# Value sums of causal attention in batches of four key steps, with six buffers of exponentials

**Profiler page.** The page is one execution under the profiler, slowest core; times in us unless marked ns, Lnnn a source line. Parts: engine busy times, 40 slices in busy tenths (PEclk is TensorE's granted clock), DMA queues, the critical chain, the costliest instruction groups (busy, mean ns, idle before and its releaser), DMA issues.

```text
span 393.2 us, 6714 instructions
## 1 busy us (share of the span) xinstructions
PE 371.8 (95%) x2234; PEld 254.0 (65%) x2234; DVE 302.9 (77%) x900; ACT 229.3 (58%) x451; POOL 125.5 (32%) x173
## 2 busy tenths in 40 slices
PE   8998999999999999999999999999889899999995
PEld 7666587655665665655665665663445588888884
DVE  2869999987987997997898897893004368999955
ACT  4966344775775775775775685685765836443100
POOL 8577757113203303303303303383493200000000
PEclk9999999999999999999999999999979999999999
DMA  7152540632621521530530648000000000000003
GB/s 214 28 100 37 94 68 4 100 63 36 97 36 30 91 47 24 90 56 12 95 62 5 96 75 319 0 3 4 2 0 3 0 3 0 0 3 0 3 0 107
DMA packets 12907, 19.70 MB, mean 50 GB/s; under 512 B 5492, under 2 KB 8564, under 8 KB 12872
## 3 DMA queue, kind: packets, MB, share of 16 engines
q1 hardware_dynamic: 10328, 18.18, 23.0%
q0 software_dynamic: 1536, 1.07, 1.6%
q10 hardware_dynamic: 1008, 0.02, 0.1%
HBM read 5.26 MB, written 1.05 MB: 16 GB/s over the span
## 4 chain that ended last, share of the span: by engine, by line
PE 68%; DVE 21%; ACT 6%; POOL 3%; issue 2%; DVEq 0%; POOLq 0%; ACTq 0%
PE ps L935 16%; PE ps L961 13%; PE ps L900 12%; DVE ps L1268 12%; PE ps L863 7%; PE ps L765 5%; PE ps L767 5%; PE ps L766 5%; DVE mpart L1261 3%; PE ps L922 2%; ACT pr L713 2%; DVE mpart L1268 2%; PE ps L773 1%; PE ps L847 1%; POOL wu_lo L549 1%
## 5 line engine op out<-in xcount | busy, mean ns | idle before, releaser
L713 ACT ACTIVATE pr<-ps 128x512 f32<-128x512 f32 (+2 forms) x320 | 154.7, 571 | 76.7 <-PE ps L961 75.8
L1268 DVE CUSTOM_DVE_ANT_0 ps<-ps,causal 128x512 f32<-128x512 f32 (+3 forms) x256 | 144.9, 616 | 17.4 <-PE ps L900 16.6
L961 PE MATMUL ps<-q_st,k_st 67*128 67x512 f32 (+7 forms) x384 | 123.4, 366 | 0.3 <-ACT pr L713 0.3
L900 PE MATMUL ps<-k_st,q_st 65*128 65x512 f32 (+7 forms) x384 | 119.3, 364 | 3.4 <-DVE mpart L1268 2.9
L961 PEld LDWEIGHTS ps<-q_st,k_st 67*128 67x128 f32 (+1 forms) x384 | 68.5, 191 | 39.8 <-issue 19.9
L900 PEld LDWEIGHTS ps<-k_st,q_st 115*128 115x128 f32 (+1 forms) x384 | 67.4, 190 | 25.4 <-DVE mpart L1268 15.6
L935 PE MATMUL ps<-pr,vx 128*32 128x512 f32 (+3 forms) x768 | 74.3, 498 | 1.9 <-ACT o_sb L699 1.0
L558 POOL TENSOR_SCALAR_AFFINE_SELECT pr<-pr 128x512 f32<-128x512 f32 x64 | 40.5, 634 | 88.6 <-ACT pr L713 88.3
L1261 DVE TENSOR_REDUCE mpart<-ps 128x1 f32<-128x384 f32 (+2 forms) x96 | 54.9, 596 | 6.8 <-PE ps L900 6.7
L935 PEld LDWEIGHTS ps<-pr,vx 128*32 128x32 f32 x768 | 19.5, 109 | 32.2 <-issue 19.4
L1268 DVE DVE_READ_ACCUMULATOR2_ANT mpart<- 128x1 f32 x256 | 36.2, 141 | 0.0
(11 more groups left out here) (190 smaller groups left out, 495.5 us busy)
## 6 DMA issues: line engine op xcount, KB each, us to landing
q_st<-base_hiq SPq DMA_DIRECT2D x28, 64.0 KB
k_st<-base_hik SPq DMA_DIRECT2D x28, 64.0 KB
q_st<-feat_hiq SPq DMA_DIRECT2D x28, 64.0 KB
k_st<-feat_hik SPq DMA_DIRECT2D x28, 64.0 KB
x_sb<-_attn_hidden_states_dram SPq DMA_DIRECT2D x4, 256.0 KB, 5.1
raw<-in_L_ffn_w_gate_dram SPq DMA_DIRECT2D x1, 1024.0 KB, 4.9
raw<-in_L_ffn_w_up_dram SPq DMA_DIRECT2D x1, 1024.0 KB, 7.1
wd<-in_L_ffn_w_down_dram SPq DMA_DIRECT2D x1, 1024.0 KB, 9.2
```

What stands on the lines that cost most here:

```text
L713: act.activation(pr[:, s % NP, 2 * hh + vs[0]:2 * hh + vs[-1] + 1, d:BANK], src, ACT.Exp, scale=SCALE).then_inc(exp_done, 1)
L900: mm = pe.matmul(ps[:, slot, at:at + n], q_st[b][0:rows, hh, i * P:(i + 1) * P], k_st[b][0:rows, hh, first:first + n], start=(v == v0), st ...
L961: mm = pe.matmul(ps[:, bank, j * width:(j + 1) * width], k_st[b][0:rows, hh, kt * P:(kt + 1) * P], q_st[b][0:rows, hh, q:q + width], start ...
L1268: ins = dve.tensor_tensor_reduce(out=ps[:, slot, at:at + n], in0=ps[:, slot, at:at + n], in1=causal[:, BANK - n:BANK], scale=1.0, scalar=- ...
```

**Starting point.**

- time, median of 3 runs: 396.59 us (395.32 to 397.03)
- the profiled execution's span: 393.2 us
- PE busy: 371.8 us (95%), 2234 matmuls
- VectorE (DVE) busy: 302.9 us (77%)
- ScalarE (ACT) busy: 229.3 us (58%)
- GpSimd (POOL) busy: 125.5 us (32%)
- chain that ended last: PE 68%, DVE 21%, ACT 6%, POOL 3%, issue 2%
- value sums, L935, PE: 768 instructions, 74.3 us
- score matmuls, L961, PE: 384 instructions, 123.4 us
- matmuls for the row maxima, L900, PE: 384 instructions, 119.3 us
- exponentials, L713, ACT: 320 instructions, 154.7 us
- row maxima with the mask, L1268, DVE: 256 instructions, 144.9 us

**Task.**

```python
scores = jnp.einsum('bhid,bhjd->bhij', q, k) / jnp.sqrt(jnp.float32(hd))     # hd = 16, S = 1024
std_out = out_proj(jax.nn.softmax(jnp.where(mask, scores, neg), axis=-1))
...
gsa_scores = scores + position_sensitivity * splat_attn
gsa_out = out_proj(jax.nn.softmax(jnp.where(mask, gsa_scores, neg), axis=-1))
blend = jnp.minimum(jnp.float32(0.03), jax.nn.sigmoid(gsa_strength) * 0.15)
return (1.0 - blend) * std_out + blend * gsa_out
```

**Change tried.**

`NP`, the number of buffers of exponentials, goes from 4 to 6. In the first seven pairs the value sums are taken whenever four steps of them are outstanding up to two steps behind the scores, that is after steps 5, 9, 13 and so on to 81. Steps 80 to 82 are summed after step 84; from there on it is one step at a time as before.

```diff
-    NP = 4
+    NP = 6
     PV_LAG = 2
+    AT_ONCE = 4
...
+            summed_to = 0
             for s in range(len(steps)):
...
-                if s < last_steps:
-                    if s % 2 == 1 and s >= PV_LAG + 1:
-                        values(s - PV_LAG - 1)
-                        values(s - PV_LAG)
-                else:
-                    values(s - PV_LAG)
+                if s >= last_steps or s + 1 - PV_LAG - summed_to == AT_ONCE:
+                    for done in range(summed_to, s + 1 - PV_LAG):
+                        values(done)
+                    summed_to = s + 1 - PV_LAG
```

**Forecast.** The prediction took TensorE to set the pace, with VectorE close behind. From 396.6 us it took 4.0 us for fewer changes of kind and added 1.0 us for VectorE's ring, giving 393.6 us, range 387.5 to 400.0 us.

**Outcome.** Slower: a run takes 5.7% more time than it did.

| | before | after |
|---|---|---|
| time, median | 396.19 us (395.32 to 397.03) | 418.57 us (417.92 to 419.00) |
| ratio, with 95% interval | | 1.0572 (1.0542 to 1.0601) |
| span and mean granted clock of the profiled execution | 393.2 us, 0.990 | 417.3 us, 0.962 |
| VectorE's waits for TensorE's row-maximum matmuls | 22.5 us (70 to 260 us) | 42.2 us (70 to 280 us) |
| TensorE's wait ahead of the transposition of the row maxima, longest in the first six pairs | 0.4 us | 1.2 us |

The change makes the kernel 5.7% slower; 393.6 us had been predicted. The lines after the change have numbers one higher: L901 is L900 of before, L962 is L961, L936 is L935, L714 is L713, L700 is L699.

What follows compares the result with a forecast made beforehand.

Steps and rivals of the forecast that it cites:

- TensorE sets the pace, VectorE is close behind: In the seven changed pairs, TensorE is busy 38.99 and VectorE 33.44 of 40 us; ScalarE, at 25.53 us, has slack.
- Changing kinds is saved 21 times, 4.0 us: TensorE's switches to value sums: 20 visits instead of 41 in the first 84 steps, 0.19 us each, saving 4.0 us.
- VectorE's total wait stays nearly the same, 1.0 us given back: VectorE's 22.5 us wait for row-maximum matmuls hardly changes; a ring full before and empty behind a batch costs 1.0 us.
- The term for ScalarE's waits: ScalarE already waits 58.7 us for scores; with its slack and six buffers, nothing was counted for it.
- The batch of four full steps takes twice 1.64, about 3.3 us: On TensorE, two full steps of sums take 1.64 us, four about 3.3 us, with nothing else sent meanwhile.
- The strongest way to a slower kernel, 404 us: VectorE's ring runs dry in each pair's long batch, costing 11.5 us against 4.0 us gained; slower by over 0.5%: chance 0.25.

**Why the prediction was wrong.**

The kernel became 5.7% slower, 418.57 us for 396.19 us, where 393.6 us had been forecast, with 387.5 to 400.0 us as the range.

**The main cause.** Taking the sums of four full-width key steps in one go leaves a stretch of 11 us with no sums and then a batch in which TensorE feeds nobody. VectorE, busy 10.32 of 11.2 us in the stretch, falls behind, TensorE waits for it, the clock goes down to half in six of seven pairs, and then VectorE stands empty for most of a batch that has become longer for it. Three kernels, each timed against the kernel before, divide the loss: with the long batch cut in two and the narrow ones left at four the ratio was 1.0125, with the long batch whole and TensorE kept busy with five useless matmuls through its wait 1.0359, and with the change as it is 1.0572. So the low clock carries 2.1% (8.8 us, 418.57 against 409.74 us), the long batch at full clock 2.3% (8.8 us, 409.74 against 400.91 us), and the narrow batches 1.25% (5 us). The clock's part is rather a lower bound: the fill may cost a little itself, and it kept the clock up in the first six pairs but not in the seventh. The six buffers alone carry nothing (ratio 1.0002).

**TensorE sets the pace, VectorE is close behind.** True as an average, and not enough. Over 40 us before, TensorE was busy 38.99 and VectorE 33.44 us. But the pairs have stages. In the 11.2 us ahead of the long batch of the change VectorE was busy 10.32 us and TensorE 9.28 us (length of the window, then busy us of TensorE, its weight loads, VectorE, ScalarE and GpSimd):

```profile
180.40:191.60 11.20, 9.28 (x39) 6.14 (x39) 10.32 (x38) 8.40 (x17) 1.09 (x2) 0.98 0.11 18
```

The chain of waits runs through VectorE there, with the copies of the row maxima (L1246 to L1254) and the scaling of a finished output (L1293 to L1297) besides the maxima. Before, a batch of sums lay in this stretch, and the longest stretches of these pairs without sums lasted 5.0 us; the change moved the batch behind the stretch.

**Changing kinds is saved 21 times, 4.0 us.** The 0.19 us a visit stand in the trace, but as time of TensorE alone, and they did not show as a gain: even with VectorE lightened and the clock up, a pair with batches of four took 29.35 us and one with batches of two 29.16 us. No run shows any part of the 4.0 us as a gain; whether it is saved and lost again elsewhere in the pair stays open.

**VectorE's total wait stays nearly the same, 1.0 us given back.** This step failed. I had assumed that the ring of four banks would be full when TensorE leaves. It was not: VectorE had two pieces left at 191.57 us and was empty 1.4 us later, with some 4 us of batch still to come. Its wait for row-maximum matmuls went from 22.5 us to 42.2 us, in windows of 190 and 210 us. That this wait costs time at full clock because VectorE has nothing to spare was tested: with about 52 us of its work left out, the one pair in which the clock stayed up lost 0.2 us (29.35 against 29.16 us) where a pair loses 1.9 us with all of the work (32.24 against 30.35 us). One pair is little, and the fastest execution of that kernel, 388.59 us, was still 5 us over batches of two at nearly the same mean clock. The term for ScalarE's waits, put at nothing, held for the scores: TensorE's matmuls had no wait for ScalarE from 70 to 280 us.

**The batch of four full steps takes twice 1.64, about 3.3 us.** The 1.64 us were misread. That batch holds one full-width step and one of 384 columns; two full-width steps took 1.85 us in the same trace:

```profile
181.16 1.85 PE ps L935 x16
185.02 1.64 PE ps L935 x16
```

So twice 1.85, or 3.7 us, was there to be read. The batch took 3.57 us at full clock, in one pair, and 4.77 to 5.89 us in the six others. The clock had no place in the sum. It does not fall because of the sums: in five of the six pairs it fell 0.1 to 2.3 us before the batch began, in the sixth (259.31 us) some 0.1 us behind the start. Ahead of the batch at 191.7 us TensorE was busy 0.58 of 2.0 us around its wait, and the granted clock went from 1.00 (2.4 GHz) to 0.50 (1.2 GHz) just before the batch. Five otherwise useless matmuls in the wait kept it at 1.00 in six pairs, and the kernel got 8.8 us faster than the change although it did more; six of them behind the wait did not, and made it 5.3 us slower. The Trainium skill, page "TensorE: Matmul & The Clock Gate", section "HAM oscillation — how this bites in real kernels", describes a kernel in which the wait between bursts of matmuls makes each burst start at the low clock. The trace here agrees in six of seven pairs, with waits for VectorE of 1.2 to 2.1 us in the place of waits for a DMA.

**The strongest way to a slower kernel, 404 us.** It named the right place, the long batch of each pair, and the right engine, and had a chance of 0.25 for its direction. For the long batch alone it was near: 11.5 us against 8.8 us at full clock. It came out 14 us short because it left out the low clock (8.8 us) and the narrow batches (5 us), and took off 4.0 us of gain that did not show.

**What stays open.** Why the clock stayed up in the second pair, with TensorE busy 0.62 of 2.0 us and the same wait of 1.2 us, is not known, nor why the fill did not keep it up in the seventh. Why two narrow batches of four cost 5 us over batches of two was not isolated. ScalarE's copy of a finished sum (L700) waits about 2 us a time for the longer batch, 26.0 us in all with the long batch cut in two, and VectorE's wait for L901 at L1268 is 22.4 against 16.6 us; which of them carries it was not tried. Sending two row-maximum pieces in the middle of the long batch did not help (423.59 us), as the shortage arises ahead of the batch; that reading is argued from its trace.

**What to carry to other kernels.**

A batch of work that feeds nobody is also the time in which the engines behind catch up. Before making it longer and rarer, look at the stages between the batches, not at the average: how busy is the second engine there, what extra work of its own lies there, and how much does it hold in its queue when the batch begins. And price TensorE's waits of one or two microseconds not only by their length: if the granted clock falls behind them, the next batch pays too, and a few filling matmuls in the wait can be worth more than they cost, as five did here (8.8 us).

**What the runs showed of the hardware.**

TensorE's granted clock fell to half after a stretch in which TensorE was merely thinned out, busy 0.58 of 2.0 us with a longest wait of 1.2 us, and stayed there for 3.4 us (191.2 to 194.6 us) although TensorE was busy all that time. It did so in six of seven pairs with equal work; in the second pair, busy 0.62 of 2.0 us with the same wait, it stayed at 1.00. With VectorE lightened it fell behind three of five waits of 0.7 us.

A time that hangs on this clock spreads: the kernel with VectorE lightened and batches of four took from 388.59 us at a mean clock of 0.989 to 397.28 us at 0.964 in ten executions, while with batches of two four executions kept within 382.56 to 383.61 us.
